# One dense expert instead of two, and expert weights fetched by SyncE

### What is the reference?

```python
scores = softmax(xf @ gate_weight.T).T            # 8 experts x 4096 tokens
vals, idx = top_k(scores.reshape(-1), 2 * 4096)   # over all pairs of expert and token
gate = zeros((8, 4096)).at[idx // 4096, idx % 4096].add(vals)
h = gelu(einsum('sd,edf->esf', xf, W1) + b1[:, None, :])    # d = 128, f = 512
y = einsum('esf,efd->esd', h, W2) + b2[:, None, :]
out = einsum('es,esd->sd', gate, y) + gelu(xf @ Ws1 + bs1) @ Ws2 + bs2
x = layernorm(x + out)
```

### What was edited?

ND, the number of dense experts, goes from two to one, so that ORDER holds 8 dense tiles and 34 gathered ones (7 x 8192 / 8 / 256 + 6). ORDER is two dense tiles, then the gathered ones in five shares with a dense tile between two shares, then two dense tiles. The weights of the dense expert and of every gathered tile are loaded by SyncE with a plain DMA from a row number that it reads into a register; GpSimd keeps the fetches of token rows and the adds. A table column that held each partition's number goes away. The sums are read back into x1l instead of hl, so each read also waits for the first multiplies of the last dense tile of its block.

```diff
-ND = 2
+ND = 1
 NQ = TOPK * (NE - ND) // NE // W + NE - ND - 1
...
-ORDER = [(k // NB, k % NB) for k in range(2)]
-for k in range(2, ND * NB):
-    ORDER += [(None, 2 * (k - 2)), (None, 2 * (k - 2) + 1), (k // NB, k % NB)]
-ORDER += [(None, q) for q in range(2 * (ND * NB - 2), NQ)]
+DENSE = [(k // NB, k % NB) for k in range(ND * NB)]
+SHARES = len(DENSE) - 3
+ORDER = DENSE[0:2]
+for j in range(SHARES):
+    ORDER += [(None, q) for q in range(NQ * j // SHARES, NQ * (j + 1) // SHARES)] + DENSE[j + 2:j + 3] * (j + 1 < SHARES)
+ORDER += DENSE[-2:]
...
-        back = hl[:].rearrange("p b f s -> p (b f s)").rearrange("p (c d) -> p c d", d=D)
+        back = x1l[:].rearrange("p (c d) -> p c d", d=D)
...
+            sp.wait_ge(w_out, 16 * NE)
+            sp.wait_ge(b_out, 16)
+            sp.wait_ge(dense_found, 1)
+            for d in range(ND):
+                row = sp.value_load(dense_row[0:1, d:d + 1], min_val=0, max_val=(NE - 1) * P)
+                sp.dma_start(dense_w[:, d, :].bitcast(F32), wd[bass.ds(row, P), :]).then_inc(dense_in[d], 16)
+            sp.wait_ge(which_done, 1)
+            for q in range(NQ):
+                if q >= AHEAD:
+                    sp.wait_ge(yt_done, job_of[q - AHEAD] + 1)
+                elif q == 3:
+                    sp.wait_ge(down_done, NT)
+                row = sp.value_load(tile_row[0:1, q:q + 1], min_val=0, max_val=(NE - 1) * P)
+                sp.dma_start(wts[q % AHEAD].bitcast(F32), wd[bass.ds(row, P), :]).then_inc(wt_in[q % AHEAD], 16)
             sp.wait_ge(added, 16 * KC * NQ)
             for b in range(NB):
                 cols = slice(NC * b, NC * (b + 1))
+                sp.wait_ge(up2, NF * (ORDER.index((ND - 1, b)) + 1))
                 sp.dma_start(back[:, cols, :].bitcast(F32), by_row(accd)[:, cols, :]).then_inc(fin_in[b], 16)
...
-            def fetch_weights(q):
-
-                if q >= AHEAD:
-                    pool.wait_ge(yt_done, job_of[q - AHEAD] + 1)
-                elif q == 3:
-                    pool.wait_ge(down_done, NT)
-                nc.gpsimd.indirect_dma_start(
-                    out=wts[q % AHEAD].bitcast(F32), out_offset=None, in_=wd,
-                    in_offset=bass.IndirectOffsetOnAxis(ap=widx[:, q:q + 1], axis=0)).then_inc(wt_in[q % AHEAD], 16)
...
-            pool.wait_ge(w_out, 16 * NE)
-            pool.wait_ge(b_out, 16)
-            pool.wait_ge(dense_found, 1)
-            for d in range(ND):
-                nc.gpsimd.indirect_dma_start(
-                    out=dense_w[:, d, :].bitcast(F32), out_offset=None, in_=wd,
-                    in_offset=bass.IndirectOffsetOnAxis(ap=dense_widx[:, d:d + 1], axis=0)).then_inc(dense_in[d], 16)
-            pool.wait_ge(widx_done, 1)
             pool.wait_ge(xd_out, 32 * NB)
             pool.wait_ge(pad_out, 16 * (NB + 2))
             for q in range(AHEAD):
-                fetch_weights(q)
                 fetch_rows(q)
             for q in range(NQ):
                 if q + AHEAD < NQ:
                     fetch_rows(q + AHEAD)
-                    fetch_weights(q + AHEAD)
                 add_rows(q)
```

More of the change, by code:

```diff
@@ L55 @@
 AHEAD = 4
-ORDER = [(k // NB, k % NB) for k in range(2)]
-for k in range(2, ND * NB):
-    ORDER += [(None, 2 * (k - 2)), (None, 2 * (k - 2) + 1), (k // NB, k % NB)]
-ORDER += [(None, q) for q in range(2 * (ND * NB - 2), NQ)]
+DENSE = [(k // NB, k % NB) for k in range(ND * NB)]
[4 more added lines that the diff above has]
+ORDER += DENSE[-2:]
 def by_row(rows):
     return rows[0:TOK, :].rearrange("(p c) d -> p c d", c=NCH)
-TABLE = (("iota", W), ("below", 2 * (NS + NE)), ("prior", 2 * (NS + NE)), ("own", 2 * NE), ("own_prior", 2 * NE), ("fulls", NE),
-         ("tile", NQ), ("minus_w", NQ), ("slot", NQ * KC), ("spare", KC), ("expert", NE), ("rest", NE), ("lane", 1), ("chunk", 2))
+TABLE = (("iota", W), ("below", 2 * (NS + NE)), ("prior", 2 * (NS + NE)), ("own", 2 * NE), ("own_prior", 2 * NE), ("fulls", TOK // W),
+         ("tile", NQ), ("minus_w", NQ), ("slot", NQ * KC), ("spare", KC), ("expert", NE), ("rest", NE), ("chunk", 2))
 MAX_ORDER = (0, 3, 1, 2)
@@ L908, in experts @@
         tab = sb("tab", [P, sum(w for _, w in TABLE)])
-        (iota, below, prior, own, own_prior, fulls, tile, minus_w, slot, spare, expert, rest, lane, chunk) = (
+        (iota, below, prior, own, own_prior, fulls, tile, minus_w, slot, spare, expert, rest, chunk) = (
             tab[:, sum(w for _, w in TABLE[:k]):sum(w for _, w in TABLE[:k + 1])] for k in range(len(TABLE)))
@@ L929, in experts @@
         dense_e = sb("dense_e", [P, ND])
-        dense_widx = sb("dense_widx", [P, ND], U32)
+        dense_row = sb("dense_row", [P, ND], U32)
         chosen = rank[:].rearrange("p (c e) -> p c e", e=NE)
@@ L934, in experts @@
         over = sb("over", [P, NE, NE])
+        filled = sb("filled", [P, NE, TOK // W])
         passed = sb("passed", [P, NQ, NE])
         which = sb("which", [P, NQ])
-        widx = sb("widx", [P, NQ], U32)
+        tile_row = sb("tile_row", [P, NQ], U32)
         onehot = sb("onehot", [P, NQ, NE])
@@ L974, in experts @@
         base_tr, base_out = sem("base_tr"), sem("base_out")
-        sel_done, pos_done, widx_done, dense_found = (sem(n) for n in ("sel_done", "pos_done", "widx_done", "dense_found"))
+        sel_done, pos_done, which_done, dense_found = (sem(n) for n in ("sel_done", "pos_done", "which_done", "dense_found"))
         dense_in = [sem(f"dense_in{k}") for k in range(ND)]
@@ L1480, in _ @@
             nc.vector.tensor_reduce(dense_e[:], passed[:, 0:ND, :], AX.X, ALU.add)
-            nc.vector.tensor_tensor(over[:], nexp[:].unsqueeze(2).to_broadcast([P, NE, NE]),
-                                    fulls.unsqueeze(1).to_broadcast([P, NE, NE]), ALU.is_gt)
+            nc.vector.tensor_tensor(filled[:], nexp[:].unsqueeze(2).to_broadcast([P, NE, TOK // W]),
+                                    fulls.unsqueeze(1).to_broadcast([P, NE, TOK // W]), ALU.is_gt)
             dve.drain()
-            nc.vector.tensor_scalar(dense_widx[:], dense_e[:], float(P), lane[:, 0:1], ALU.mult, ALU.add).then_inc(dense_found, 1)
-            nc.vector.tensor_reduce(tiles[:], over[:], AX.X, ALU.add)
+            nc.vector.tensor_scalar(dense_row[:], dense_e[:], float(P), None, ALU.mult).then_inc(dense_found, 1)
+            nc.vector.tensor_reduce(tiles[:], filled[:], AX.X, ALU.add)
             cols = ncol[:, 0:NS].rearrange("p (e c) -> p e c", e=NE)
@@ L1497, in _ @@
             dve.drain()
-            nc.vector.tensor_scalar(widx[:], which[:], float(P), lane[:, 0:1], ALU.mult, ALU.add).then_inc(widx_done, 1)
+            nc.vector.tensor_scalar(tile_row[:], which[:], float(P), None, ALU.mult).then_inc(which_done, 1)
             dve.wait_ge(hl_done, NF * NT)
@@ L1677, in slot_tables @@
         own=(e == of).reshape(P, -1), own_prior=-1.0 * ((col > 0) & (e == (col - 1) // NCH)).reshape(P, -1),
-        fulls=row(W * e), tile=row(np.arange(NQ)), minus_w=row(-W * np.arange(NQ)), slot=P * np.arange(NQ * KC)[None, :] + p,
-        spare=(1 + P * np.arange(KC)[None, :] + p) / NCH, expert=row(e), rest=row(NE - 1 - e), lane=p,
+        fulls=row(W * np.arange(TOK // W)), tile=row(np.arange(NQ)), minus_w=row(-W * np.arange(NQ)), slot=P * np.arange(NQ * KC)[None, :] + p,
+        spare=(1 + P * np.arange(KC)[None, :] + p) / NCH, expert=row(e), rest=row(NE - 1 - e),
         chunk=np.where(c[:, :, 0] > 0, 1, np.where(of[:, :, 0] > 0, 1 - NCH, 0)))
```

### Where does the old version spend its time?

The page is one execution under the profiler, slowest core; times in us unless marked ns, Lnnn a source line. Parts: engine busy times, 40 slices in busy tenths (PEclk is TensorE's granted clock), DMA queues, the critical chain, the costliest instruction groups (busy, mean ns, idle before and its releaser), DMA issues. The chain is left out here.

```text
span 834.5 us, 16060 instructions
## 1 busy us (share of the span) xinstructions
PE 718.0 (86%) x4873; PEld 520.4 (62%) x4873; DVE 574.7 (69%) x1605; ACT 525.8 (63%) x1078; POOL 479.5 (57%) x677
## 2 busy tenths in 40 slices
PE   4899999999999999999997688889999999987700
PEld 1566665655656656566664465688788888876600
DVE  2777777777777776767772666758878778775536
ACT  1176756666566667576665576438788787876504
POOL 5265645655555546564544755552788788887520
PEclk8699999999999999999998989999999999999955
DMA  3412214225242061421601700082576675665343
GB/s 107 94 34 73 56 31 129 57 78 95 50 119 64 19 152 35 122 57 31 141 1 58 245 15 1 13 301 77 139 185 156 170 183 152 172 178 145 70 114 101
DMA packets 52902, 83.86 MB, mean 100 GB/s; under 512 B 10561, under 2 KB 35009, under 8 KB 47841
## 3 DMA queue, kind: packets, MB, share of 16 engines
q1 hardware_dynamic: 38160, 42.58, 19.7%
q0 software_dynamic: 14672, 40.43, 18.3%
HBM read 51.51 MB, written 18.90 MB: 84 GB/s over the span
## 5 line engine op out<-in xcount | busy, mean ns | idle before, releaser
L600 ACT ACTIVATE pexp<-ps 128x512 f32<-128x512 f32 (+1 forms) x384 | 194.1, 528 | 133.2 <-PE ps L701 129.6
L819 DVE TENSOR_REDUCE rmax<-ps 128x2 f32<-128x256 f32 (+3 forms) x256 | 207.8, 820 | 85.6 <-PE ps L688 81.7
L577 POOL TENSOR_SCALAR_AFFINE_SELECT pexp<-pexp 128x256 f32<-128x256 f32 x256 | 98.1, 407 | 174.1 <-ACT pexp L600 170.9
L701 PE MATMUL ps<-qk,km 128*128 128x512 f32 (+3 forms) x512 | 177.4, 392 | 1.6 <-ACT pexp L600 1.5
L684 PE MATMUL ps<-km,qk 128*128 128x128 f32 (+3 forms) x512 | 133.6, 343 | 7.3 <-DVE rmax L819 4.6
L701 PEld LDWEIGHTS ps<-qk,km 128*128 128x128 f32 x512 | 89.5, 193 | 78.1 <-ACT pexp L600 61.8
L1565 DVE TENSOR_TENSOR hl<-h,hh 128x256 fp32r<-128x256 f32 (+1 forms) x180 | 90.2, 517 | 33.9 <-ACT hh L1193 31.3
L1104 POOL DMA_INDIRECT accd<-early_sb,idx x58 | 96.1, 1656 | 28.7 <-issue 15.9
L684 PEld LDWEIGHTS ps<-km,qk 128*128 128x128 f32 x512 | 88.3, 195 | 21.5 <-DVE rmax L819 9.0
L715 PE MATMUL ps<-pexp,vaug 128*32 128x512 f32 (+3 forms) x1024 | 95.7, 448 | 2.4 <-POOL pexp L577 2.4
L1094 POOL DMA_INDIRECT xg<-xd,idx x58 | 60.7, 1046 | 33.1 <-DVE idx L1540 17.3
(11 more groups left out here) (228 smaller groups left out, 1580.3 us busy)
## 6 DMA issues: line engine op xcount, KB each, us to landing
qk<-den SPq DMA_DIRECT2D x96, 128.0 KB, 2.4
wd<-w_own SPq DMA_DIRECT2D x8, 1024.0 KB, 6.7
w_stage<-w SPq DMA_DIRECT2D x18, 256.0 KB, 6.2
xq<-xT SPq DMA_DIRECT2D x8, 256.0 KB, 3.2
xv<-xT SPq DMA_DIRECT2D x8, 256.0 KB, 2.9
xres<-xr SPq DMA_DIRECT2D x8, 256.0 KB, 2.9
xd<-xn SPq DMA_DIRECT2D x8, 256.0 KB, 4.3
accd<-early_sb SPq DMA_DIRECT2D x8, 256.0 KB, 3.6
```

Source lines behind the costliest of these rows:

```text
L577: nc.gpsimd.affine_select(out=blk, in_=blk, compare_op=ALU.is_ge, fill=0.0, base=0, pattern=[[0, 2], [1, P]], channel_multiplier=-1).then_ ...
L600: nc.scalar.activation(pexp[:, g % 2, u, first:first + width], ps[:, 3 + k, 0:width], ACT.Exp, scale=SCALE).then_inc(b_exp, 1)
L701: last = nc.tensor.matmul(ps[:, 3 + k, at:at + S - P * i], km[:, g, u, P * i:P * (i + 1)], qk[:, g, P * i:S], start=(at == 0), stop=True, ...
L819: nc.vector.tensor_reduce(rmax[:, g % 2, i, 2 * jp:2 * jp + 2], scores, AX.X, ALU.max).then_inc(a_max, 1)
```

### How fast was the old version?

| what | before |
|---|---|
| time, median of 3 (lowest to highest) | 838.87 us (834.58 to 840.38) |
| time of the profiled execution | 836.36 us |
| its span in the trace | 834.5 us |
| TensorE multiplies busy | 718.0 us, 86% |
| VectorE busy | 574.7 us, 69% |
| ScalarE busy | 525.8 us, 63% |
| GpSimd busy | 479.5 us, 57% |
| mean granted TensorE clock | 0.947 of full speed |
| between 660 and 700 us: TensorE, GpSimd busy | 38.62 of 40, 32.38 of 40 us |

### What was expected?

GpSimd was taken to bound the kernel: 29 intervals (194 us) plus an end of 30.2 make 224 against 220.4, plus 3.5; less about 0.8 and up to 0.2 per transfer pair, net put at minus 1: 838 us, 826 to 850.

### Did it help?

The change made the kernel slower by 3.5%.

A forecast was written before the change was run, and what follows sets the result against it.

The forecast's parts named there:

- GpSimd sets the pace of the tiles: Once dense and gathered tiles run, GpSimd bounds the kernel, with 0.30 us between transfers; 7.92 us a tile before.
- TensorE, forecast to fall off the path with one dense expert: TensorE's work on dense and gathered tiles falls from 226 us, close to GpSimd's, to 197 and no longer bounds.
- 29 saturated intervals make 194 us: From the first add, GpSimd at 6.68 us a tile without the 1.24 us weight load; 24 intervals made 190 before.
- up to 0.2 us less per pair of transfers: GpSimd's transfer pairs might each take up to 0.2 us less if the queue is less crowded.
- The other side named in the forecast: Next add waits over 5 us for a landing beside weights; 7.1 us a tile, 852 us; slower by over 1%: 0.18.
- Five more gathered tiles against a cheaper tile: GpSimd's saturated stretch and end: five more tiles at 6.68 instead of 7.92 us; 224 against 220.4 us, plus 3.5.
- The final part: From the last saturated add to the last landing: 30.2 us, unchanged; the final layer norm behind it the same.
- 0.8 earlier: About 0.8 us fewer selection operations, for one dense expert less.

### Why was the prediction wrong?

The main cause of the slower time: the weight loads, moved from GpSimd's queue to SyncE's, no longer stand in a fixed place among GpSimd's adds. A tile's sums are added in two halves, one DMA each; where a load starts within 0.9 us of the second of them, that add lands 6.0 to 7.7 us after its issue instead of 3.2 to 3.4, and the next tile's add, which must wait for it, comes late. After the change 15 of 29 tiles had such a wait, 30.8 us in all, as much as the whole loss. With the loads cut from 1 MB to 8 KB and nothing else changed, the kernel took 835.80 us instead of 865.67.

- Forecast: GpSimd sets the pace of the tiles. Right. With the loads cut, it showed gaps of 0.30 us only, at 6.54 us a tile. TensorE, forecast to fall off the path with one dense expert, did: its multiplies were busy for 28.52 of 40 us between 660 and 700 us, against 38.62 before.
- Forecast: without the weight load a tile costs GpSimd 6.68 us, "29 saturated intervals make 194 us". This is the step that failed. GpSimd's own work was sized well (6.54 with the loads cut), but the step put the wait for the landing of the add before at nothing, as if the load left and nothing took its place: the interval became 7.55 us, the 29 intervals 219 us, 25 us over the forecast and nearly all of the miss (865.67 against 838). Nine of the 29 tiles took 9.21 us on average.
- Forecast: up to 0.2 us less per pair of transfers because the queue is less crowded. Wrong in sign where it matters: the loads left GpSimd's queue, and the adds in flight still met them. Nor is the gain itself shown. With the loads cut a tile took 6.54 us, 0.14 below the forecast's 6.68; but with the loads left on GpSimd it took 7.82, which is 6.58 without their 1.24.
- The other side named in the forecast was this very mechanism, an add that lands over 5 us after its issue, with 7.1 us a tile and 852 us. The wait was seen, but it was sized by one late landing per tile of about 5 us; landings of 6 to 7.7 us in a third of the tiles, and of 3.9 to 5.2 in some others, came out at 7.55, and slower by over 1% was given a chance of 0.18 only. The trace of before could hint at this: its adds, too, had 1 MB loads in flight beside them, but nearly every load was issued about 3.2 us ahead of the second add, and landings of 3.3 to 4.8 us stayed hidden in a cycle of 7.9.
- Five more gathered tiles against a cheaper tile: the balance was forecast as about even, and with the loads cut it is (ratio 0.998). One dense expert alone, with the loads on GpSimd, took 872.54 us; from there SyncE's loads gained 6.9 us, where with the loads cut to 8 KB they gained 36.7. SyncE's loads alone, with two dense experts, took 830.82 against 836.72 before. There TensorE's 14.8 us for a dense and two gathered tiles leave GpSimd slack, and late landings mostly vanish in it. The change thus took the half that helps and put it where there is no slack.
- The final part was forecast to stay, and did within 1.4 us. The first add came 2.4 us later instead of 0.8 earlier, a term for which the forecast showed no row; the cause stays open.

That the wait is what turns late landings into time was shown by giving even and odd tiles arrays of their own, so that an add waits only for the one of two tiles before: 832.86 us with every load in place, with half of the sums not read back. That the moment of the load matters, and not only its bytes, was shown twice. With nearly every load starting about 0.26 us behind the second add the kernel took 898.83 us (8.90 us a tile). With each load tied to a landing, mostly 2 to 3.8 us ahead of the second add, it took 858.72 us (7.18): the adds landed after 3.70 us on average, as before the change (3.80), and what stayed of the cost was TensorE waiting 47.5 us for weights that now came late.

On the sharing, the Trainium skill ("DMA: Bandwidth & Descriptors", section "Issuing engines are not separate DMA queues") says that DMAs started by different engines end up on the same 16 DMA engines and interleave there; the trace is in line with that, with 7.69 us to the landing of an add beside SyncE's load and 3.28 us for one without. Its section "Queues, rings and completion order" adds that a DMA engine turns from queue to queue packet by packet, and that the write which reports a transfer as landed waits for all earlier writes of that DMA engine, whichever queue they came from. Either would delay a small add behind a large load; no run here tells the two apart. What protected the adds before was the load's place and not the shared queue, as far as seven tiles can show it: in the kernel with each load tied to a landing, SyncE's load started 3.0 to 3.8 us ahead of the second add in seven tiles, and these adds landed 3.2 to 3.5 us after their issue, against 3.3 to 4.8 before, with GpSimd's loads mostly 3.2 us ahead. Not tried was a kernel that gives every load this place and does not make the weights late.

### What carries over to other kernels?

Here moving the loads to an idle queue saved the issuing engine's time, not the transfers': before such a move, look for a small transfer on the critical path that somebody waits for, and ask when the moved one will now start against it. Program order on one queue can be a schedule that nobody wrote down; when it goes, the pacing has to be put back, without making the moved transfer late, or the wait has to be given more room (two arrays in turn took it off the path here). And judge each half of a change by itself: here one half gained 0.8% and the other lost 4.0%.

### What did the runs show of the hardware?

- An accumulating indirect DMA of 128 rows of 512 bytes landed 3.2 to 3.4 us after its issue in the last tiles, with no load in flight. Beside a 1 MB load it depended on when the load was issued: 6.0 to 7.7 us where that was within 0.9 us of the add (9.21 us a tile), 3.9 to 5.2 where it was 1.1 to 2.4 us ahead of it (7.48), and 3.2 to 3.5 in the seven tiles of the kernel with each load tied to a landing where it was 3.0 to 3.8 us ahead. In the first case the add landed 0.4 to 0.6 us behind the load.
- The loads themselves hardly changed with the queue: from issue to landing medians of 5.8 and 6.0 us on GpSimd's queue before and of 5.9 and 6.1 us on SyncE's after.
- A semaphore increment that GpSimd's program has behind two row fetches took effect ahead of them: at 595.5 us in the profile of the kernel with the load tied to GpSimd's row fetches, where the first of the two fetches starts at 597.96, and SyncE's load followed the increment by 0.8 us. All 30 such increments came 0.2 to 2.9 us ahead of their fetches. Where an edit is to set a moment, read from the trace which moment it set.
